# The second attention's products as plain f32 matmuls, its weights kept as loaded

## The chip, the cores and the metric

The kernel runs on one core of a Trainium2 chip, as one program. Its time is the device time in microseconds of that core; three runs gave 1747.93, 1748.57 and 1749.28 us, a median of 1748.57 us. Engines: TensorE (PE; its weight loads are listed apart as PEld), VectorE (DVE), ScalarE (ACT), GpSimd (POOL), SyncE (SP), which only issues DMAs.

## What is computed

The model has four layers on `x` of 8 batches x 256 tokens x 256 features: cross-attention, a routed feed-forward layer (8 experts, one each token), a second cross-attention, a second routed layer (two experts each token), and a tail of two more attentions and two dense layers. The change lies in the second attention and in the stage of the first experts, beside which its weights are loaded. That attention is, with b batches, n = 256, 16 heads of 64 and a causal mask:

```python
def _L1_xattn_ref(q, k, v, w_q, w_k, w_v, w_o):
    ...
    qh = (q @ w_q.T).reshape(b, n, H, D_K).transpose(0, 2, 1, 3)
    kh = (k @ w_k.T).reshape(b, n, H, D_K).transpose(0, 2, 1, 3)
    vh = (v @ w_v.T).reshape(b, n, H, D_V).transpose(0, 2, 1, 3)
    scores = jnp.einsum('bhid,bhjd->bhij', qh, kh) / math.sqrt(D_K)
    causal = jnp.tril(jnp.ones((n, n), dtype=bool))
    scores = jnp.where(causal[None, None], scores, -jnp.inf)
    attn = jax.nn.softmax(scores, axis=-1)
    out = jnp.einsum('bhij,bhjd->bhid', attn, vh)
    out = out.transpose(0, 2, 1, 3).reshape(b, n, H * D_V)
    return out @ w_o.T
```

Here q is the normalised x, k and v are the context. All is float32.

## The kernel before

Stages follow each other with a barrier between them: first attention, gates and dispatch, first experts (`expert_tiles` with tag `f0_`, 23 tiles of 128 tokens), second attention (`attention1`), gates and dispatch, second experts (39 tiles), tail.

**Precision.** The operands of four kinds of product of the second attention (the projections of queries, keys and values, the scores, the output projection) are held as two halves in the type fp32r: high is the value cast to fp32r, low is the value minus high. One product is then three matmuls, high x high, low x high, high x low, added up in PSUM (`three`, line 798, with `PASSES`; for the scores the loop at line 866). Transposes (`turn`), the product with V (`values`) and all of the experts use f32 operands directly. An f32 matmul that isn't a transpose stands in the trace as two MATMUL records, an fp32r matmul as one; the type in the name's row reads f32 for both, so it is the line that tells them apart: L802 and L869 are fp32r, L816, L1599, L1609, L231 and L303 are f32.

**Units and steps.** The second attention is written as units of one pair of heads: 8 units a batch, 64 in all. Every engine runs the same list of steps; in step n TensorE transposes the probabilities of unit n-4 (`turn`, L843), makes the scores of unit n-2 (`scores`: four bf16 matmuls that put in the mask, L862, then the products, L869), at every fourth step the V projection for 8 heads (`project_values`, 512 columns), at some steps the turn of a normalised batch (`turn_rows`, L904) or the router (`route`, L916), then a quarter of an output tile (`output`, unit n-10), the product with V of unit n-5 (`values`, L816) and last the query and key projection of unit n (`project`). The order on each queue is the order of this loop; semaphores order the engines.

**Tiles in the array.** In `scores` the two heads of a unit lie in partitions 0 to 63 and 64 to 127, so the two matmuls (i = 0, 1) use one half of the array's rows each; in `values` each writes one half of its columns. The other products use the array whole.

**The halves.** Weights: `split_weights` (L665) loads each of the four (1 MB) into `a1_raw` with a DMA of POOL's queue during the first experts and makes high and low there, one piece behind each gather of a tile's rows (L680, L692, L695). Context and x: `split(b)` runs on ACT (L951, L953) and then POOL (L1172, L1174), once a batch. Queries and keys: ACT makes high out of PSUM (`parts`, L1000), DVE low (L1107). Attention output: DVE both (L1060, L1062).

In `attention1` the names are: `a_src` the halves of x and context, `a_qk` those of a unit's queries and keys, `a_work` probabilities, `a_ps` PSUM, `xt` the turned x. `f_w` are expert weights, `f_xg` gathered rows.

Of the kernel before, what the change touches and what calls it, by code (L numbers as in the profile page):

```python
# [664 lines left out]
def split_weights(nc, ctx, io):  # L665

    H64 = H * D1
    names = ("wq", "wk", "wv", "wo")
    shapes = ([P, DK, H64], [P, DK, H64], [P, DK, H64], [P, H64 // P, D])
    high = [ctx.enter_context(nc.sbuf_tensor("a1_%s_high" % n, s, F32R)) for n, s in zip(names, shapes)]  # L670
    low = [ctx.enter_context(nc.sbuf_tensor("a1_%s_low" % n, s, F32R)) for n, s in zip(names, shapes)]
    raw = [ctx.enter_context(nc.sbuf_tensor("a1_raw%d" % n, [P, DK * H64], F32)) for n in range(2)]
    FIRST = 4

    def beside(pool, i, loaded, made):

        def load(n):
            if n >= 2:
                pool.wait_ge(made, 4 * (n - 1))
            pool.dma_start(raw[n % 2][:, :].rearrange("p (a n) -> p a n", a=shapes[n][1]),  # L680
                           io["a1_" + names[n]].rearrange("k p n -> p k n")).then_inc(loaded, 16)

        if i in (1, 2):
            load(i - 1)
        if FIRST <= i < FIRST + 16:
            n, step = divmod(i - FIRST, 4)
            cols = slice(step // 2 * H64, (step // 2 + 1) * H64)
            h, l = (t[:, :, :].rearrange("p a n -> p (a n)")[:, cols] for t in (high[n], low[n]))
            if step == 0:
                pool.wait_ge(loaded, 16 * (n + 1))  # L690
            if step % 2 == 0:
                pool.tensor_copy(h, raw[n % 2][:, cols]).then_inc(made, 1)  # L692
            else:
                pool.wait_ge(made, 4 * n + step)
                pool.tensor_tensor(l, raw[n % 2][:, cols], h, ALU.subtract).then_inc(made, 1)  # L695
            if step == 3 and n < 2:
                load(n + 2)
    return high, low, beside


def attention1(nc, top, x, xt, io, consts, weights, ys, dest, share, router):
# [10 lines left out]
    PASSES = ((0, 0), (1, 0), (0, 1))  # L712
# [3 lines left out]
    with top.stage() as ctx:  # L716
        def sb(name, shape, dt=F32):
            return ctx.enter_context(nc.sbuf_tensor("a1_" + name, shape, dt))

        high, low = weights  # L720
        wq, wk, wv, wo = ((h[:, :, :], l[:, :, :]) for h, l in zip(high, low))
        ctx_raw = sb("ctx_raw", [P, 2, DK, S])
        src = sb("src", [P, 2, 2, 2, DK, S], F32R)
        qk = sb("qk", [P, 2, 2, 2, S], F32R)
# [10 lines left out]
        o = [sb("o_" + n, [P, 2 * U, S], F32R) for n in ("high", "low")]  # L735
# [3 lines left out]
        (ctx_in0, ctx_in1, src_high, src_split, qk_proj, v_proj, qk_high, qk_low,  # L739
         v_out, s_ready, max_done, bias_done, exp_done, recip_done, shares_done, t_ready, t_out0, t_out1, pv_done,  # L740
         o_high, o_low, wo_ready, resid_done, half_set, added, parts_done, stats2, stats3, root_chain, root2, root3,
         norm2, norm3, turned2, turned3, out2, out3, routed, logits_out, stored) = (
             top.semaphore("a1_" + n) for n in (
                 "ctx_in0", "ctx_in1", "src_high", "src_split",
                 "qk_proj", "v_proj", "qk_high", "qk_low", "v_out", "s_ready",
                 "max_done", "bias_done", "exp_done", "recip_done", "shares_done", "t_ready", "t_out0", "t_out1",
                 "pv_done", "o_high", "o_low", "wo_ready", "resid_done", "half_set", "added", "parts_done", "stats2",
# [3 lines left out]
        ctx_in = (ctx_in0, ctx_in1)  # L751
# [23 lines left out]
        def _(sp):  # L775
            def load(b):
                if b >= 2:
                    sp.wait_ge(src_split, 2 * (b - 1))
                sp.dma_start(ctx_raw[:, b % 2, :, :], io["ctxT"][b].rearrange("(k p) s -> p k s", p=P)
                             ).then_inc(ctx_in[b % 2], 16)  # L780
# [16 lines left out]
        def _(pe):  # L797
# [8 lines left out]
            def values(u):  # L806
# [5 lines left out]
                if u >= 1:  # L812
                    pe.wait_ge(o_low, upto(u - 1))
# [130 lines left out]
        def _(act):  # L944
# [58 lines left out]
            for n in steps:  # L1003
# [13 lines left out]
                if is_unit(n):  # L1017
                    parts(n)
# [1696 lines left out]
```

## Time and profile before

| | us |
|---|---|
| median of three runs | 1748.57 |
| profiled execution | 1752.61 |
| its span, first to last instruction | 1750.7 |
| TensorE busy (matmuls) | 1485.2, 85% of the span |
| VectorE busy | 841.1, 48% |
| ScalarE busy | 523.7, 30% |
| GpSimd busy | 447.2, 26% |
| mean granted TensorE clock | 0.927 of full speed |

All durations are of the profiled execution; it was 4.0 us longer than the median of the runs, 1.9 us of it outside the span. The shares are averages over stages of different kinds, so the sections below go by stretches: the first experts run from about 345 to 521 us, the second attention from about 523 to 960 us.

### The profile page before, as it was taken

What the parts mean: (1) busy time and instruction counts of PE and PEld (TensorE: products, weight loads), DVE (VectorE), ACT (ScalarE), POOL (GpSimd) and SP (SyncE); (2) the same over time, 40 slices, a digit from 0 to 9 for tenths busy, and PEclk for the clock granted to TensorE, in tenths of its full rate; (3) what the DMA queues carried; (4) which work ended last, traced back from release to release, by engine and by line L of the source; (5) the groups of instructions that cost most, each with busy time, mean ns of one, the idle gap of its engine ahead of it and who ended that gap; (6) DMA issues with size and microseconds to landing.
All of it is one profiled execution on the core that took longest, in us unless ns stands there. A gap on an engine that the chain in (4) does not pass through costs nothing. (4 is left out here: it accounts for less than half of the span.)

```text
span 1750.7 us, 31837 instructions
## 1 busy us (share of the span) xinstructions
PE 1485.2 (85%) x11282; PEld 1288.4 (74%) x11282; DVE 841.1 (48%) x2319; ACT 523.7 (30%) x1300; POOL 447.2 (26%) x699
## 2 busy tenths in 40 slices
PE   3688998399986999999996399999999978985675
PEld 2466665289975788888885399999999966864564
DVE  3667773322213766666665511111111126876996
ACT  0233333022213444545442011111111112334553
POOL 2213211133304343434322100000000026640222
PEclk8799999599997999999998599999999989997888
DMA  5746430476311000000000444144327141100000
GB/s 124 124 69 107 89 50 14 159 271 205 124 39 36 9 7 19 20 13 19 8 7 13 157 168 168 36 156 170 119 99 285 49 132 55 61 7 1 13 12 25
DMA packets 94860, 141.90 MB, mean 81 GB/s; under 512 B 10208, under 2 KB 77280, under 8 KB 94624
## 3 DMA queue, kind: packets, MB, share of 16 engines
q1 hardware_dynamic: 75920, 106.42, 20.0%
q0 software_dynamic: 8672, 24.91, 5.8%
q10 hardware_dynamic: 10160, 9.18, 1.5%
q8 instruction: 62, 1.02, 0.2%
q14 instruction: 46, 0.38, 0.1%
HBM read 113.22 MB, written 14.42 MB: 73 GB/s over the span
## 5 line engine op out<-in xcount | busy, mean ns | idle before, releaser
L1599 PEld LDWEIGHTS f_ph<-f_xgT,f_w 128*128 128x128 f32 x3232 | 373.7, 193 | 10.7 <-DMA f_w<-in_f_w 4.3
L1599 PE MATMUL f_ph<-f_xgT,f_w 128*128 128x128 f32 x3232 | 375.0, 277 | 5.5 <-DMA f_w<-in_f_w 4.0
L1609 PE MATMUL f_py<-f_w,f_hT 128*128 128x256 f32 x992 | 224.4, 379 | 0.0
L1609 PEld LDWEIGHTS f_py<-f_w,f_hT 128*128 128x128 f32 x992 | 183.6, 190 | 22.7 <-issue 0.2
L1572 POOL DMA_INDIRECT f_xg<-normed_x,order x62 | 59.5, 959 | 498.2 <-PE f_px L1588 463.6
L1673 DVE TENSOR_TENSOR f_hT<-f_ph,f_gate_o 128x512 f32<-128x512 f32 x78 | 54.0, 692 | 262.9 <-ACT f_gate_o L1635 262.9
L983 ACT ACTIVATE a_work<-a_ps,a_bias 128x128 f32<-128x128 f32 (+1 forms) x256 | 104.3, 420 | 171.9 <-issue 86.7
L1183 POOL TENSOR_TENSOR a_work<-a_work,a_recip 128x256 f32<-128x256 f32 (+1 forms) x128 | 103.1, 827 | 148.0 <-DVE a_recip L1102 147.0
L1635 ACT ACTIVATE f_gate_o<-f_ph 128x512 f32<-128x512 f32 x78 | 46.6, 597 | 295.2 <-PE f_ph L1599 295.1
L571 DVE CUSTOM_DVE_ANT_0 a_shut_s<-a_ps,a_neg 128x256 f32<-128x256 f32 x256 | 93.1, 420 | 52.0 <-PE a_ps L246 51.6
L485 ACT ACTIVATE a_pT<-a_ps 128x1024 f32<-128x1024 f32 x64 | 65.6, 1025 | 123.2 <-PE a_ps L246 123.2
L1107 DVE TENSOR_TENSOR a_qk<-a_ps,a_qk 128x512 fp32r<-128x512 f32 x64 | 44.3, 692 | 96.8 <-ACT a_qk L1000 96.8
L1680 DVE TENSOR_SCALAR f_hT<-f_ph,f_b 128x128 f32<-128x128 f32 x92 | 25.9, 345 | 89.6 <-PE f_ph L1599 89.6
L2492 POOL TENSOR_TENSOR f_sq<-f_s,f_magic 128x1024 bf16<-128x1024 f32 x16 | 30.3, 1893 | 138.8 <-DVE f_s L2388 138.8
L1084 DVE TENSOR_REDUCE a_top_s<-a_ps 128x2 f32<-128x256 f32 (+1 forms) x128 | 64.2, 544 | 2.6 <-PE a_ps L869 2.6
L1641 ACT ACTIVATE f_hT<-f_ph,f_b 128x128 f32<-128x128 f32 x92 | 26.4, 369 | 121.4 <-PE f_ph L1599 121.3
L869 PE MATMUL a_ps<-a_qk 64*128 64x256 f32 x768 | 62.6, 296 | 0.0
L802 PE MATMUL a_ps<-a_src,a_wq_high 128*128 128x256 f32 x256 | 58.4, 310 | 4.5 <-POOL a_src L1174 4.3
L1686 DVE COPY f_yg<-f_py 128x256 f32<-128x256 f32 x39 | 16.6, 425 | 93.4 <-PE f_py L1609 93.4
L843 PE MATMUL a_ps<-ident,a_work 128*128 128x128 f32 x384 | 53.2, 275 | 7.9 <-POOL a_work L1183 3.6
L432 POOL TENSOR_SCALAR a_ve<-a_mv 128x2 f32<-128x2 f32 x16 | 3.1, 191 | 214.3 <-DVE a_mv L526 191.2
L816 PE MATMUL a_ps<-a_work,a_V 128*64 128x128 f32 x768 | 56.0, 281 | 1.8 <-issue 1.6
(320 smaller groups left out, 2929.6 us busy)
## 6 DMA issues: line engine op xcount, KB each, us to landing
f_w<-in_f_w SPq DMA_DIRECT2D x70, 1024.0 KB, 7.3
sorted_y<-f_yg ACTq DMA_DIRECT2D x62, 128.0 KB, 1.7
a_qs<-a_part SPq DMA_DIRECT2D x48, 128.0 KB, 4.0
a_ks<-a_part POOLq DMA_DIRECT2D x48, 128.0 KB, 6.4
normed_x<-a_xn SPq DMA_DIRECT2D x16, 256.0 KB, 2.1
x<-in_x SPq DMA_DIRECT2D x8, 256.0 KB, 5.4
a_mask<-in_mask SPq DMA_DIRECT2D x8, 256.0 KB, 6.8
a_maskT<-in_maskT SPq DMA_DIRECT2D x8, 256.0 KB, 7.9
```

What stands on the lines that cost most here:

```text
L485: act.activation(pT[:, u // 2 % 2, 2 * (u % 2):2 * (u % 2) + 2, :, :].rearrange("p j t n -> p j (t n)"), ps[:, ST:ST + 2, :], ACT.Exp, sca ...
L571: a = dve.tensor_tensor_reduce(out=shut_s[:, j, t, :], in0=ps[:, bank(m) + j, t * S:(t + 1) * S], in1=neg[:, m // U % 3, t, :], scale=1.0, ...
L802: mm = pe.matmul(out, left[a][c], right[b][c], start=start and i == 0, stop=stop and i == len(todo) - 1)
L816: mm = pe.matmul(o_ps[i * W:(i + 1) * W, block, :], V[:, c, h + i, :], pT[:, s, i, (c + block) * P:(c + block + 1) * P], start=(c == 0), s ...
L869: mm = pe.matmul(ps[:, SB + 2 * s + i, t * S:(t + 1) * S], qk[r, s, a, 0, t * P:(t + 1) * P], qk[r, s, b, 1, :], start=False, stop=(n == l ...
L983: act.activation(prob[:, s, i, t * P:(P if t == 0 else TRI)], ps[:, SB + 2 * s + i, t * S:(t * S + P * (t + 1))], ACT.Exp, bias=bias[:, s, ...
L1084: dve.tensor_reduce(top_s[:, s, t, :], ps[:, SB + 2 * s:SB + 2 * s + 2, t * S:t * S + P * (t + 1)], AX.X, ALU.max).then_inc(max_done, 1)
L1183: pool.tensor_tensor(part, part, recip[:, s, t, :].unsqueeze(2).to_broadcast([P, 2, P * (t + 1)]), ALU.mult).then_inc(shares_done, 1)
L1572: pool.indirect_dma_start(xg[:, i % 2, :], None, xs, bass.IndirectOffsetOnAxis(ap=order[:, i:i + 1], axis=0)).then_inc(x_ready[i % 2], 16)
L1599: mm = pe.matmul(ph[:, q, n, f * P:(f + 1) * P], w[:, s, k, (q * FQ + f) * P:(q * FQ + f + 1) * P], xgT[:, s, k, :], start=(k == 0), stop= ...
L1609: mm = pe.matmul(py[:, s, 0:D], hT[:, s, f, :], w2[:, s, f, :], start=(f == 0), stop=(f == FT - 1))
L1673: dve.tensor_tensor(hT[:, s, q * FQ:(q + 1) * FQ, :].rearrange("p f n -> p (f n)"), ph[:, q, 1, :], gate_o[:, q, :], ALU.mult).then_inc(h_ ...
```

## The change

`split_weights` becomes `kept_weights`: the four weights are loaded once each by POOL's queue into f32 tiles, behind the gathers of tiles 3, 7, 11 and 15, and nothing is cast or subtracted. In the attention every product is one f32 matmul in place of three fp32r ones. The two score products are also cut to the causal columns: 128 for the first 128 queries, 256 for the others. The context is read from its own tile (three buffers), x from `xt`. The splits on ACT and POOL are gone; queries and keys leave PSUM in one DVE copy, the attention output in one DVE copy.

```diff
+        if i % 4 == 3 and i // 4 < len(kept):
+            name = list(kept)[i // 4]
+            pool.dma_start(kept[name][:, :, :], io["a1_" + name].rearrange("k p n -> p k n")).then_inc(loaded, 16)
...
-            def three(out, left, right, start=True, stop=True):
-
-                todo = [(a, b, c) for a, b in PASSES for c in range(len(left[0]))]
-                for i, (a, b, c) in enumerate(todo):
-                    mm = pe.matmul(out, left[a][c], right[b][c], start=start and i == 0,
-                                   stop=stop and i == len(todo) - 1)
-                return mm
...
-                    mm = three(ps[:, OB, t * S:(t + 1) * S],
-                               [[a[:, m // U % 2 * U + c, t * P:(t + 1) * P]] for a in o], [[w[:, c, :]] for w in wo],
-                               start=(c == 0), stop=(c == U - 1))
+                    mm = pe.matmul(ps[:, OB, t * S:(t + 1) * S], o[:, m // U % 2 * U + c, t * P:(t + 1) * P], wo[:, c, :],
+                                   start=(c == 0), stop=(c == U - 1))
...
-                for t in range(TB):
-                    for n, (a, b) in enumerate(PASSES):
-                        for i in range(2):
-                            r = slice(i * W, (i + 1) * W)
-                            mm = pe.matmul(ps[:, SB + 2 * s + i, t * S:(t + 1) * S],
-                                           qk[r, s, a, 0, t * P:(t + 1) * P], qk[r, s, b, 1, :], start=False, stop=(n == len(PASSES) - 1),
-                                           skip_group_check=True)
+                pe.wait_ge(qk_out, upto(u))
+                for t in range(TB):
+                    for i in range(2):
+                        r = slice(i * W, (i + 1) * W)
+                        mm = pe.matmul(ps[:, SB + 2 * s + i, t * S:t * S + (t + 1) * P], qk[r, s, 0, t * P:(t + 1) * P],
+                                       qk[r, s, 1, 0:(t + 1) * P], start=False, stop=True, skip_group_check=True)
...
             def project(u):
-                slot, c0 = u // U % 2, u % U
+                b, c0 = u // U, u % U
                 if u % U == 0:
-                    pe.wait_ge(src_split, upto(u // U, 2))
+                    pe.wait_ge(ctx_in[b % 3], 16 * (b // 3 + 1))
+                    pe.wait_ge(out2, b + 1)
...
-                for which, w in enumerate((wq, wk)):
-                    mm = three(ps[:, QK, which * S:(which + 1) * S],
-                               [[a[:, c, c0 * P:(c0 + 1) * P] for c in range(DK)] for a in w],
-                               [[src[:, slot, which, a, c, :] for c in range(DK)] for a in range(2)])
+                for which, (w, src) in enumerate(((wq, xt[:, :, b * S:(b + 1) * S]), (wk, ctxT[:, b % 3, :, :]))):
+                    for c in range(DK):
+                        mm = pe.matmul(ps[:, QK, which * S:(which + 1) * S], w[:, c, c0 * P:(c0 + 1) * P], src[:, c, :],
+                                       start=(c == 0), stop=(c == DK - 1))
...
-                    three(ps[:, SB + t, :],
-                          [[src[:, slot, 1, a, c, t * P:(t + 1) * P] for c in range(DK)] for a in range(2)],
-                          [[w[:, c, half * 512:(half + 1) * 512] for c in range(DK)] for w in wv]
-                          ).then_inc(v_proj, 1)
+                    for c in range(DK):
+                        mm = pe.matmul(ps[:, SB + t, :], ctxT[:, slot, c, t * P:(t + 1) * P],
+                                       wv[:, c, half * 512:(half + 1) * 512], start=(c == 0), stop=(c == DK - 1))
+                    mm.then_inc(v_proj, 1)
...
-                dve.tensor_copy(o[0][:, s, :].rearrange("p (t n) -> p t n", n=P), o_ps).then_inc(o_high, 1)
-                dve.wait_ge(o_high, upto(u))
-                dve.tensor_tensor(o[1][:, s, :].rearrange("p (t n) -> p t n", n=P), o_ps,
-                                  o[0][:, s, :].rearrange("p (t n) -> p t n", n=P), ALU.subtract).then_inc(o_low, 1)
+                dve.tensor_copy(o[:, s, :].rearrange("p (t n) -> p t n", n=P), o_ps).then_inc(o_out, 1)
...
             def parts(u):
                 s = u % 2
-                dve.wait_ge(qk_high, upto(u))
-                dve.tensor_tensor(qk[:, s, 1, :, :].rearrange("p a n -> p (a n)"), ps[:, QK, :],
-                                  qk[:, s, 0, :, :].rearrange("p a n -> p (a n)"), ALU.subtract).then_inc(qk_low, 1)
+                dve.wait_ge(qk_proj, upto(u))
+                if u >= 2:
+                    dve.wait_ge(s_ready, upto(u - 2))
+                dve.tensor_copy(qk[:, s, :, :].rearrange("p a n -> p (a n)"), ps[:, QK, :]).then_inc(qk_out, 1)
```

On TensorE, one step in the middle of the attention stands so before, from the transposes to the query and key projection (L802 is the line of `three`):

```order
L843 MATMUL a_ps<-ident,a_work 128x128 x6
L862 MATMUL a_ps<-tri,identb 128x128 x4
L869 MATMUL a_ps<-a_qk 128x256 x12
L802 MATMUL a_ps<-a_wo_high,a_o_high 128x256
L802 MATMUL a_ps<-a_wo_high,a_o_low 128x256
L802 MATMUL a_ps<-a_wo_low,a_o_high 128x256
...
L816 MATMUL a_ps<-a_work,a_V 64x128 x6
L802 MATMUL a_ps<-a_src,a_wq_high 128x256 x2
L802 MATMUL a_ps<-a_src,a_wq_low 128x256 x2
L802 MATMUL a_ps<-a_src,a_wq_high 128x256 x2
L802 MATMUL a_ps<-a_src,a_wk_high 128x256 x2
```

The same step of the changed kernel (`project` is line 847, `scores` 834, `output` 795 there):

```order
L809 MATMUL a_ps<-ident,a_work 128x128 x6
L828 MATMUL a_ps<-tri,identb 128x128 x4
L834 MATMUL a_ps<-a_qk 128x128 x2
L834 MATMUL a_ps<-a_qk 128x256 x2
L795 MATMUL a_ps<-a_wo,a_o 128x256 x2
L783 MATMUL a_ps<-a_work,a_V 64x128 x6
L847 MATMUL a_ps<-xt,a_wq 128x256 x2
L847 MATMUL a_ps<-a_ctxT,a_wk 128x256 x2
```

The order of the kinds of work is the same. The projection has 4 matmuls where it had 12, the output 2 where it had 6, the scores 4 where they had 12, two of these of half the columns.

On POOL, at the start of the first experts, before (gathers of tiles 0 to 7 and what stands between them):

```order
L1572 DMA f_xg<-normed_x,order 128x256 x2
L680 DMA a_raw<-in_a_wq 128x2x1024
L1572 DMA f_xg<-normed_x,order 128x256 [waits f0_turned]
L680 DMA a_raw<-in_a_wk 128x2x1024
L1572 DMA f_xg<-normed_x,order 128x256 [waits f0_turned] x2
L692 CAST a_wq_high<-a_raw 128x1024 [waits f0_beside_in]
L1572 DMA f_xg<-normed_x,order 128x256 [waits f0_turned]
L695 TENSOR_TENSOR a_wq_low<-a_raw,a_wq_high 128x1024 [waits f0_beside_made]
```

The same place in the changed kernel:

```order
L1500 DMA f_xg<-normed_x,order 128x256 x2
L1500 DMA f_xg<-normed_x,order 128x256 [waits f0_turned] x2
L675 DMA a_wq<-in_a_wq 128x2x1024
L1500 DMA f_xg<-normed_x,order 128x256 [waits f0_turned] x4
L675 DMA a_wk<-in_a_wk 128x2x1024
```

The first weight's load has moved from behind the second gather to behind the fourth, the second's from behind the third to behind the eighth; the third's and fourth's stand behind the 12th and the 16th.

## Rows read from the trace of the kernel before

**Rows 1.** Busy time by stretch; columns: window, busy of each engine, granted clock, DMA share, GB/s.

```profile
353.00:378.00 25.00, 24.75 (x163) 22.51 (x162) 5.16 (x17) 4.58 (x15) 7.92 (x7) 1.00 0.89 295
...
535.00:540.00 5.00, 0.72 (x4) 0.69 (x4) 0.00 (x0) 1.63 (x3) 3.54 (x4) 0.50 0.18 52
...
600.00:900.00 300.00, 293.66 (x2743) 256.53 (x2742) 201.31 (x481) 146.65 (x523) 118.98 (x183) 1.00 0.04 13
```

**Rows 2.** Timeline of TensorE, one step and the next; start us, length us, then the instructions.

```profile
605.35 0.39 PE L802 MATMUL a_ps<-a_wo_high,a_o_high 128*128 128x256 f32 x1
...
606.26 0.88 PE L816 MATMUL a_ps<-a_work,a_V 128*64 128x128 f32 x12
607.07 0.51 PE L802 MATMUL a_ps<-a_src,a_wq_high 128*128 128x256 f32 x2
...
608.61 0.82 PE L843 MATMUL a_ps<-ident,a_work 128*128 128x128 f32 x6
609.26 0.39 PE L862 MATMUL a_ps<-tri,identb 128*128 128x128 bf16 x4
609.58 0.98 PE L869 MATMUL a_ps<-a_qk 64*128 64x256 f32 x12
610.49 1.20 PE L802 MATMUL a_ps<-a_wv_high,a_src 128*128 128x512 f32 x4
...
613.34 0.28 PE L802 MATMUL a_ps<-a_wo_high,a_o_high 128*128 128x256 f32 x1
```

**Rows 3.** Timeline of TensorE in the first experts.

```profile
502.47 3.62 PE L1609 MATMUL f_py<-f_w,f_hT 128*128 128x256 f32 x16
505.93 3.73 PE L1599 MATMUL f_ph<-f_xgT,f_w 128*128 128x128 f32 x32
509.50 0.38 PE L1588 MATMUL f_px<-ident,f_xg 128*128 128x128 f32 x2
```

**Rows 4.** Timeline of TensorE in the first attention.

```profile
155.54 1.99 PE L231 MATMUL a_ps<-a_wv,a_ctxT 128*128 128x256 f32 x8
157.47 0.85 PE L303 MATMUL a_ps<-a_pT,a_V 128*32 128x256 f32 x12
```

**Rows 5.** Timeline of all engines where the second attention starts.

```profile
535.06 0.60 ACT L957 ACTIVATE xt<-a_ps 128x512 f32<-128x512 f32 x1 [18.66 <-PE a_ps L904]
...
537.99 1.26 POOL L1174 TENSOR_TENSOR a_src<-xt,a_src 128x512 fp32r<-128x512 f32 x1
...
539.31 0.58 PE L802 MATMUL a_ps<-a_src,a_wq_high 128*128 128x256 f32 x1 [4.28 <-POOL a_src L1174]
```

**Rows 6.** Waits of TensorE, 540 to 945 us: total us, times, longest.

```profile
PE a_ps L862 <- ACT xt L957: 4.5, 8, 1.5
PE a_ps L843 <- POOL a_work L1183: 3.6, 8, 0.9
PE a_ps L843 <- DVE a_o_low L1062: 3.4, 3, 1.3
PE a_ps L904 <- DVE a_xn L1051: 2.8, 6, 1.6
```

**Rows 7.** Groups by line: busy us, mean ns, idle before.

```profile
L1062 DVE TENSOR_TENSOR a_o_low<-a_ps,a_o_high 128x256 fp32r<-128x256 f32 x64 | 27.2, 424 | 2.2
L1000 ACT ACTIVATE a_qk<-a_ps 128x512 fp32r<-128x512 f32 x64 | 38.9, 607 | 29.5 <-PE a_ps L802 29.3
```

**Rows 8.** Timelines of POOL, SP and TensorE in the first experts.

```profile
347.41 0.78 POOL L680 DMA_DIRECT2D a_raw<-in_a_wk  x1
352.60 0.98 POOL L1572 DMA_INDIRECT f_xg<-normed_x,order  x1 [4.42 <-PE f_px L1588]
...
353.66 0.38 SPq L1545 DMA_DIRECT2D f_w<-in_f_w  x1
...
386.32 0.75 POOL L680 DMA_DIRECT2D a_raw<-in_a_wv  x1 [0.30 <-POOL a_wq_low L695]
...
395.32 0.94 PE L1599 MATMUL f_ph<-f_xgT,f_w 128*128 128x128 f32 x6 [2.20 <-DMA f_w<-in_f_w]
```

**Rows 9.** Waits of TensorE in the first experts, 366 to 535 us.

```profile
PE f_ph L1599 <- DMA f_w<-in_f_w: 4.0, 3, 2.2
```

More of the change, by code:

```diff
@@ L662, in _, with kept_weights, beside @@
                     take_out(i, 1)
-def split_weights(nc, ctx, io):
+def kept_weights(nc, ctx, io):
     H64 = H * D1
[L668 to L698, printed above, removed]
+    shapes = {"wq": [P, DK, H64], "wk": [P, DK, H64], "wv": [P, DK, H64], "wo": [P, H64 // P, D]}
+    kept = {n: ctx.enter_context(nc.sbuf_tensor("a1_" + n, shape, F32)) for n, shape in shapes.items()}
+    def beside(pool, i, loaded):
+        if i % 4 == 3 and i // 4 < len(kept):
+            name = list(kept)[i // 4]
+            pool.dma_start(kept[name][:, :, :], io["a1_" + name].rearrange("k p n -> p k n")).then_inc(loaded, 16)
+    return kept, beside
 def attention1(nc, top, x, xt, io, consts, weights, ys, dest, share, router):
@@ L718, in sb @@
             return ctx.enter_context(nc.sbuf_tensor("a1_" + name, shape, dt))
[L720 to L724, printed above, removed]
+        wq, wk, wv, wo = (weights[n] for n in ("wq", "wk", "wv", "wo"))
+        ctxT = sb("ctxT", [P, 3, DK, S])
+        qk = sb("qk", [P, 2, 2, S])
         V = sb("V", [P, TB, H, W])
@@ L965, in _ @@
             rows_turned(0, turned2, out2)
-            split(0)
             def turned(u):
@@ L1014, in _ @@
                 if behind(n, BEHIND) is not None:
-                    act.wait_ge(src_split, 2 * (behind(n, BEHIND) + 1))
+                    act.wait_ge(qk_proj, upto((behind(n, BEHIND) + 1) * U - 1))
                     rows_turned(behind(n, BEHIND), turned3, out3)
-                if is_unit(n):
-                    parts(n)
-                if in_front(n, 4) is not None:
-                    split(in_front(n, 4))
         @block.vector
@@ L1190, in _ @@
             gather(1)
-            split(0)
             for n in steps:
@@ L1200, in _ @@
                     root(behind(n, 2 * U + 2), mv3, stats3, rstd3, norm3, root3)
-                if in_front(n, 4) is not None:
-                    split(in_front(n, 4))
 def chained(engine, sem):
@@ L1575, in _ @@
                 if beside:
-                    beside(pool, i, beside_in, beside_made)
+                    beside(pool, i, beside_in)
+            if beside:
+                pool.wait_ge(beside_in, 16 * 4)
         @block.tensor
```

63 lines of the change are left out of this document (19 added, 44 removed).

## The prediction

> **What bounds the kernel now.** The change touches two stages, so I read the busy times by stretch first [rows 1]. In 300 us in the middle of the second attention TensorE's matmuls are busy for 293.66 us at a granted clock of 1.00; DVE has 201.31, ACT 146.65, POOL 118.98. So there TensorE sets the pace, and what the others do costs only where it makes TensorE wait. Next the waits of TensorE: from 540 to 945 us the four largest add up to 14.3 us, about two a batch of 0.4 us each and some longer ones in the first and last units [rows 6]. Then the timeline of one step [rows 2], whose blocks follow without a gap: output 605.35 to 606.26 (0.91 us), product with V 0.81, projection 607.07 to 608.61 (1.54), transposes 0.65, mask 0.32, scores 609.58 to 610.49 (0.91). That is 5.14 us a unit; at every fourth step the V projection adds 2.85 us (610.49 to 613.34). What the change does to these blocks is the answer.
>
> **What a product costs in each form.** In the projection of before, 12 fp32r matmuls of 256 columns take 1.54 us [rows 2], 0.12 each with about 0.1 at the start. An f32 product has two records. In the first experts 16 records of 256 columns run from 502.47 to 505.93, 0.216 us each, and 32 of 128 columns from 505.93 to 509.50, 0.11 each [rows 3]. So one f32 product of 256 columns costs 2 x 0.216 = 0.43 us, three fp32r products 3 x 0.12 = 0.36. Plain f32 has fewer instructions, but more time in the array.
>
> Where the array changes between whole and halves, time goes too. In the first attention 8 f32 records stand between a product on half rows and one on quarter columns, and take 155.54 to 157.47 = 1.93 us [rows 4]; 8 x 0.216 is 1.73, so both changes together cost 0.20, one about 0.10. The changed kernel changes layout at the same places as the old one.
>
> **TensorE, block by block.**
> - Projection: 4 products, 8 records, 1.73 + 0.10 (one change ahead of it) = 1.83 us, against 1.54: +0.29.
> - Output: 2 products, 4 records, 0.86 + 0.20 = 1.06, against 0.91: +0.15.
> - Scores: 4 products on half the rows, two side by side. No row shows f32 on half rows. fp32r does run side by side: 12 records in 0.91 us [rows 2] are 6 x 0.12 + 0.20, not 12 x 0.12. f32 on half columns does too: the 12 records of the product with V take 0.81 us, and one after another they would take 12 x 0.11 = 1.3. I take f32 on half rows as side by side: two slots of 128 columns and two of 256, 2 x 0.11 + 2 x 0.216 + 0.20 = 0.85 against 0.91: -0.06. One after another it would be 4 x 0.11 + 4 x 0.216 + 0.20 = 1.50: +0.59. If the two weight loads a slot fill up the short slots alone, these double: +0.16.
> - These three: 64 units x (0.29 + 0.15 - 0.06) = 64 x 0.38 = **+24.3 us**.
> - V projection: 4 products of 512 columns, 8 records. No row has f32 with 512 columns; from 128 to 256 the record went from 0.11 to 0.216, so I take 0.43: 8 x 0.43 + 0.10 = 3.54 against 2.85, +0.69, in 16 places **+11.0 us**. From below, a record can hardly take less than the fp32r matmul of 512 columns does now (2.85 / 12 = 0.24): 8 x 0.24 + 0.10 = 2.0, -0.83, in all -13; from above, 0.47 a record, +16.
>
> The Trainium skill, in "TensorE: Matmul & The Clock Gate", section "Back-to-back issue gap", puts a sustained stream of matmuls of 512 columns at about 131 ns each. By that, with two such matmuls for one f32 record, the 8 records would take 2.1 us, the block 2.2, and this term would be -10 us in place of +11. The trace doesn't agree where it can be compared: 12 fp32r matmuls of 512 columns took 2.85 us, 240 ns each.
>
> **What goes off the other engines.**
> - At the start of the attention, x is turned at 535.06 + 0.60 = 535.66, and TensorE starts its first projection at 539.31, when the last split on POOL is done [rows 5]. These splits go; the first projection needs only the turned x and the context: **-3.6 us** (0 if it then waits for something else). The granted clock is 0.50 there [rows 1], and the first microseconds run at half speed in either kernel; that the start comes sooner changes this by some 1.5 us either way.
> - Waits in the steady part: transposes for POOL's shares (3.6 us in 8), mask for ACT's copy of x (4.5 in 8), turned rows for DVE (2.8 in 6) [rows 6]. Each step gives the others 0.4 us more, ACT has 0.61 less a unit (the copy of queries and keys, [rows 7]) and POOL two subtractions of 1.26 less a batch. The two short kinds should go, the longer ones of the first units in part: **-5 us** of these 10.9 (between 0 and -10.9).
> - At the end, with no projections left, TensorE waits for DVE's second half of the output (3.4 us in 3) [rows 6]. That operation, 0.42 us [rows 7], is gone: 3 x 0.42 = **-1.3 us**. The output blocks before these waits are on the path and stay counted.
> - DVE's new copy of queries and keys waits for TensorE instead of for ACT. Behind it on DVE's queue stand the transposes' copy and the maxima of the next step. It is ready as soon as the projection ends, sooner than the subtraction that it replaces, and DVE is two thirds busy: 0. If that cover were gone, the projection at the end of the next step would wait.
> - SP's load of a batch's context now waits for the end of the projections two batches ahead of it, so it has a whole batch's time before its use: 0.
>
> **The first experts.** TensorE is busy 24.75 of 25 us from 353 to 378, and the DMA engines 0.89 [rows 1]; three experts' weights, 2 MB each, arrive there one after another. Before, the second attention weight was issued at 347.41, ahead of this stretch. Now the first is issued behind the fourth gather, 352.60 + 0.98 = 353.6, together with the expert load of 353.66 [rows 8]. 1 MB at the 295 GB/s of this stretch is 3.6 us; part of it goes into slack: **+2 us** (0 to +3.5). The second comes at 383.7 where the third was issued at 386.32 before, ahead of a 2.2 us wait for expert weights [rows 8, 9]: I leave that wait as it is. POOL's casts and subtractions there ran beside a full TensorE, and no wait is put down to them: 0.
>
> **Sum.** 24.3 + 11.0 - 3.6 - 5 - 1.3 + 2 = **+27.4 us**. The profiled execution goes from 1752.61 to 1780.0. It stands 4.0 above the median of the runs, so the median goes from 1748.57 to **1776.0 us**.
>
> **The rivals.**
> - *Score pairs one after another* (f32 on half rows doesn't overlap): +0.65 more a unit, 64 x 0.65 = +42, 1818 us. For: no row shows the form. Against: fp32r on half rows and f32 on half columns both overlap. 7%.
> - *Short score slots bound by their two weight loads*: 64 x 0.22 = +14, 1790 us. For: two full-width loads a slot of 0.11, where the product with V loads half as many columns. Against: fp32r slots of 0.12 hold two full loads. 13%.
> - *Records of 512 columns as fast as fp32r ones*: 24 us less, 1752 us. For: no row of f32 with 512 columns. Against: f32 doubles from 128 to 256 columns, and nothing suggests that it stops. 3%. (By the Trainium skill's figure above it would be 21 less, 1755 us.)
> - *Not slower: an f32 record here costs what an fp32r matmul costs.* Then the cut in instructions is a cut in time, and the change doesn't trade passes for passes. In units of 256 columns the changed blocks hold 64 x (8 + 4 + 3) + 16 x 16 = 1216 slots; at 0.12 in place of 0.216 they are 117 us shorter, and the kernel ends near 1659 us. It decides from 27.4 / 1216 = 0.023 less a slot, at 0.193 us. For: from the names alone the matmuls look alike, and there are 8 where there were 12. Against: every f32 row of whole array with 256 columns gives 0.216 [rows 3, 4], also in the other attention. 4%.
> - The forecast: 73%.
>
> **Range and chances.** In the forecast's own case the small terms may go to their ends: all waits gone (-5.9), nothing lost in the first experts (-2), clock 1.5 either way; or no waits gone (+5), +1.5 in the experts, no gain at the start (+3.6). They won't all go one way: 1766 to 1785. The 13% of short slots lie at 1790 with a spread of a few us, and I take them in: 1766 to 1793. Outside are the score pairs, the two fast cases and the tails. A difference of 0.2%, 3.5 us, is about what a measurement of this kernel can tell from none. Faster by more: 0.04. Within: 0.02 (the 512-column case at its edge). Slower: 0.94.
>
> **What would show it.** In the profile after: the projection block at 1.83 us and its records 0.216 apart; the output block at 1.06; scores at 0.85 (1.07 or 1.50 by the rivals); V projection at 3.5; the first projection under 0.2 us behind the copy of x; waits of TensorE on POOL and ACT near nothing; a batch of 8 units about 4.4 us longer in matmul blocks (8 x 0.38 + 2 x 0.69). I am wrong if f32 records here are closer than 0.2 us, or if the attention still ends before 965 us.

## The result and the profile after

| | us |
|---|---|
| before, median of four runs | 1748.92 (1747.93 to 1752.84) |
| after, median of four runs | 1770.56 (1770.18 to 1772.53) |
| ratio, 95% interval | 1.0121 (1.0103 to 1.0138) |
| profiled execution of after, its span | 1770.48, 1768.6 |

The change made the kernel slower by 1.2%, 21.6 us between the medians. The forecast was 27.4 us more, 1776.0 us, with a range of 1766 to 1793.

The busy times of the whole page first. TensorE has 704 matmul records fewer and 34 us more to do; every other engine has less:

```profile
PE 1519.3 (86%) x10578; PEld 1261.9 (71%) x10578; DVE 805.9 (46%) x2255; ACT 485.2 (27%) x1220; POOL 398.5 (23%) x667
```

The same 300 us of the second attention as in [rows 1], and the same 25 us in the first experts, which lie 8.5 us later in that stage here because it starts sooner; columns as there:

```profile
353.00:378.00 25.00, 21.47 (x139) 19.79 (x138) 3.52 (x11) 4.19 (x14) 1.89 (x2) 0.93 0.70 235
...
600.00:900.00 300.00, 299.67 (x2073) 219.48 (x2070) 163.75 (x405) 111.77 (x439) 97.14 (x158) 1.00 0.04 13
```

In these 300 us of the attention TensorE has no idle time left (293.66 of 300 before, 299.67 now). In the first experts it went the other way: 24.75 of 25 us before, 21.47 now.

The timeline of TensorE in the steady part answers to [rows 2]:

```profile
702.10 0.93 PE L834 MATMUL a_ps<-a_qk 64*128 64x128 f32 x8
702.95 1.13 PE L795 MATMUL a_ps<-a_wo,a_o 128*128 128x256 f32 x4
704.01 0.88 PE L783 MATMUL a_ps<-a_work,a_V 128*64 128x128 f32 x12
704.82 1.13 PE L847 MATMUL a_ps<-xt,a_wq 128*128 128x256 f32 x4
705.79 1.03 PE L847 MATMUL a_ps<-a_ctxT,a_wk 128*128 128x256 f32 x4
706.65 0.82 PE L809 MATMUL a_ps<-ident,a_work 128*128 128x128 f32 x6
707.31 0.39 PE L828 MATMUL a_ps<-tri,identb 128*128 128x128 bf16 x4
707.62 0.93 PE L834 MATMUL a_ps<-a_qk 64*128 64x128 f32 x8
708.48 3.70 PE L858 MATMUL a_ps<-a_wv,a_ctxT 128*128 128x512 f32 x8
712.02 1.03 PE L795 MATMUL a_ps<-a_wo,a_o 128*128 128x256 f32 x4
```

Read the starts, not the lengths, since the lengths overlap: scores 707.62 to 708.48 = 0.86 us, output 702.95 to 704.01 = 1.06, projection 704.82 to 706.65 = 1.83, V projection 708.48 to 712.02 = 3.54. Forecast were 0.85, 1.06, 1.83 and 3.54.

A V projection stands at every fourth step, so every second one marks a batch of 8 units. Before and after, three marks each:

```profile
659.36 0.97 PE L802 MATMUL a_ps<-a_wv_high,a_src 128*128 128x512 f32 x3
...
709.36 1.20 PE L802 MATMUL a_ps<-a_wv_high,a_src 128*128 128x512 f32 x4
...
759.36 1.20 PE L802 MATMUL a_ps<-a_wv_high,a_src 128*128 128x512 f32 x4
```

```profile
655.74 3.70 PE L858 MATMUL a_ps<-a_wv,a_ctxT 128*128 128x512 f32 x8
...
761.22 3.70 PE L858 MATMUL a_ps<-a_wv,a_ctxT 128*128 128x512 f32 x8
```

The period was 50.00 and is 52.74 (with the mark at 708.48 above): +2.74. The four blocks, added up over the undisturbed steps of one batch, give +4.38: projection 2.32, output 1.16, V projection 1.32 (2.87 to 3.54 each, from start to start), scores -0.42. The rest, 1.64 us a batch, is time that TensorE waited before and doesn't now.

The start of the attention answers to [rows 5]:

```profile
533.27 0.60 ACT L912 ACTIVATE xt<-a_ps 128x512 f32<-128x512 f32 x1 [18.69 <-PE a_ps L869]
...
534.01 2.05 PE L847 MATMUL a_ps<-xt,a_wq 128*128 128x256 f32 x4 [0.78 <-ACT xt L912]
```

The first projection follows the turned x by 0.14 us, where it was 3.65. The waits of TensorE from 540 to 945 us, as in [rows 6], in total, times and longest:

```profile
PE a_ps L828 <- ACT xt L912: 1.3, 1, 1.3
PE a_ps L809 <- DVE a_o L1002: 0.6, 1, 0.6
PE a_ps L809 <- POOL a_work L1114: 0.3, 1, 0.3
```

By stage, in the two profiled executions (an experts' stage from its first matmul to its last; the others from the start of their first matmul to the start of the next stage's first):

| | before | after |
|---|---|---|
| start of the span and first attention (code unchanged) | 326.8 | 318.8 |
| gates and dispatch (unchanged) | 18.7 | 18.2 |
| first experts | 174.5 | 181.2 |
| second attention, from its first turned rows | 429.1 | 441.3 |
| second gates, dispatch and experts (unchanged) | 460.6 | 461.7 |
| tail, to the end of the span (unchanged) | 327.1 | 333.5 |

(14.0 us lie between the first experts and the second attention in either kernel.) The unchanged stages differ by several us from one execution to the next: over all kernels here the first attention took 316.7 to 326.8 us, and before's profiled execution is the longest. Between these two executions -8.0, -0.5, +1.1 and +6.4 come to -1.0. What the change did is +6.7 in the first experts and +12.2 in the attention, 18.9 us together; the other 2.7 of the 21.6 between the medians can't be given to a stage.

### The profile page after: what moved, and what is told of

Its sections match the earlier page's. It is cut to its first block and busy times, and to the rows that moved or that the text cites. A ratio compares the mean times of both kernels' runs of the same rounds, so it can differ in the third digit from the quotient of the medians.

```text
span 1768.6 us, 30245 instructions
## 1 busy us (share of the span) xinstructions
PE 1519.3 (86%) x10578; PEld 1261.9 (71%) x10578; DVE 805.9 (46%) x2255; ACT 485.2 (27%) x1220; POOL 398.5 (23%) x667
## 5 line engine op out<-in xcount | busy, mean ns | idle before, releaser
L1048 DVE COPY a_qk<-a_ps 128x512 f32<-128x512 f32 x64 | 44.2, 691 | 82.6 <-PE a_ps L847 82.6
L847 PE MATMUL a_ps<-xt,a_wq 128*128 128x256 f32 x256 | 73.1, 408 | 0.8 <-ACT xt L912 0.8
L795 PE MATMUL a_ps<-a_wo,a_o 128*128 128x256 f32 x256 | 69.1, 394 | 0.5 <-DVE a_o L1002 0.5
L847 PE MATMUL a_ps<-a_ctxT,a_wk 128*128 128x256 f32 x256 | 66.6, 383 | 0.0
L1002 DVE COPY a_o<-a_ps 128x256 f32<-128x256 f32 x64 | 27.1, 424 | 82.2 <-PE a_ps L783 82.0
L926 ACT ACTIVATE a_work<-a_ps 128x384 f32<-128x384 f32 x64 | 31.4, 491 | 110.7 <-PE a_ps L809 110.7
L858 PE MATMUL a_ps<-a_wv,a_ctxT 128*128 128x512 f32 x128 | 60.0, 611 | 0.0
```

The source lines that it names most:

```text
L795: mm = pe.matmul(ps[:, OB, t * S:(t + 1) * S], o[:, m // U % 2 * U + c, t * P:(t + 1) * P], wo[:, c, :], start=(c == 0), stop=(c == U - 1))
L847: mm = pe.matmul(ps[:, QK, which * S:(which + 1) * S], w[:, c, c0 * P:(c0 + 1) * P], src[:, c, :], start=(c == 0), stop=(c == DK - 1))
L858: mm = pe.matmul(ps[:, SB + t, :], ctxT[:, slot, c, t * P:(t + 1) * P], wv[:, c, half * 512:(half + 1) * 512], start=(c == 0), stop=(c == ...
```

## The experiments

"Period" is one batch of the second attention, read as above; "attention" and "experts" are the stages of the table, each from one profiled execution.

| kernel | median | ratio to before, 95% | period | attention | experts |
|---|---|---|---|---|---|
| before | 1748.92 | | 50.00 | 429.1 | 174.5 |
| after | 1770.56 | 1.0121 (1.0103 to 1.0138) | 52.74 | 441.3 | 181.2 |
| e1_late | 1764.55 | 1.0096 (1.0076 to 1.0116) | 52.74 | 440.8 | 173.1 |
| e2_side | 1777.09 | 1.0175 (1.0147 to 1.0203) | 53.33 | 452.0 | 181.0 |
| e7_full | 1781.18 | 1.0175 (1.0149 to 1.0201) | 54.41 | 454.9 | 180.2 |
| e3_nosplit | 1749.0 | 0.9996 (0.9983 to 1.001) | 50.07 | 428.5 | 173.5 |
| e5_dve_both | 1749.08 | 0.9979 (0.996 to 0.9997) | 49.40 | 422.4 | 178.2 |
| e6_act_only | 1730.19 | 0.9875 (0.984 to 0.991) | 48.20 | 412.3 | 174.7 |
| e8_cut | 1749.03 | 0.9981 (0.9963 to 1.0) | 49.98 | 428.6 | 175.5 |
| e4_mixed | 1726.15 | 0.9885 (0.9859 to 0.9911) | 47.97 | 409.1 | 175.1 |
| e9_best | 1724.82 | 0.9853 (0.9821 to 0.9884) | 47.97 | 408.3 | 176.0 |
| e11_act_copy | 1724.4 | 0.9855 (0.9833 to 0.9877) | 47.83 | 407.3 | 174.8 |

Ratios are each against runs of before made beside them, whose medians were 1748.07 us for e1 to e4, 1750.41 for e5, e6, e8 and e9, and 1750.64 for e7 and e11. Medians of different groups can therefore be compared only to about 2.5 us.

### Where the weights are loaded

e1_late is the changed kernel with its four weights loaded behind the gathers of tiles 11 to 14 of the first experts.

```diff
-        if i % 4 == 3 and i // 4 < len(kept):
-            name = list(kept)[i // 4]
+        if 11 <= i < 11 + len(kept):
+            name = list(kept)[i - 11]
```

> The changed kernel with the four weight loads issued behind the gathers of tiles 11, 12, 13 and 14, where few expert weights are on their way, in place of 3, 7, 11 and 15. Theory (the load beside the dense stretch of expert weights delays these, and the waits bring the clock down): TensorE's waits for expert weights in the first experts fall from 6.5 us to about 3, the two stretches of half clock near 358 and 392 us go, the stage from its first product to its last takes 175 us in place of 181, and the kernel 1764 to 1766 us. Rival (the 6.7 us that the stage grew are luck of the run, or come from POOL's queue): the stage stays at 178 to 181 us and the kernel at 1770 to 1771.

The medians are 6.0 us apart, 5.2 when each is taken against before's runs beside it. The runs of the two kernels don't overlap (1763.77 to 1768.34 against 1770.18 to 1772.53), though the intervals of the ratios just do. The first experts are 8.1 us shorter in the profile. The changed kernel's own timeline shows what stood there. The attention weight is issued 0.11 us ahead of an expert load, and TensorE then waits for expert weights 2.70 us, where before's longest such wait was 2.20:

```profile
344.99 0.79 POOL L675 DMA_DIRECT2D a_wq<-in_a_wq  x1
...
345.10 0.38 SPq L1473 DMA_DIRECT2D f_w<-in_f_w  x1
...
357.17 5.02 PE L1529 MATMUL f_ph<-f_xgT,f_w 128*128 128x128 f32 x28 [2.70 <-DMA f_w<-in_f_w]
...
391.28 2.08 PE L1529 MATMUL f_ph<-f_xgT,f_w 128*128 128x128 f32 x13 [2.14 <-DMA f_w<-in_f_w]
```

Its busy times by stretch, just behind these two waits:

```profile
358.40:361.80 3.40, 3.40 (x19) 3.40 (x17) 0.00 (x0) 1.14 (x4) 0.00 (x0) 0.51 0.98 333
392.50:395.90 3.40, 3.40 (x18) 3.40 (x17) 0.00 (x0) 1.14 (x4) 0.00 (x0) 0.50 1.07 375
```

TensorE's waits ahead of these matmuls, from 335 to 535 us, in the changed kernel and then in e1_late (the profile names no releaser for the ones called "issue", but they stand at the same kind of place, ahead of the first product with a new block of weights):

```profile
PE f_ph L1529 <- DMA f_w<-in_f_w: 6.5, 4, 2.7
PE f_ph L1529 <- issue: 0.8, 1, 0.8
```

```profile
PE f_ph L1529 <- issue: 1.7, 2, 0.9
PE f_ph L1529 <- DMA f_w<-in_f_w: 0.9, 1, 0.9
```

and e1_late's busy times there:

```profile
353.00:378.00 25.00, 24.19 (x166) 22.25 (x165) 5.49 (x19) 5.75 (x20) 3.44 (x4) 1.00 0.76 243
386.00:400.00 14.00, 13.11 (x94) 12.14 (x93) 1.98 (x6) 2.67 (x9) 0.94 (x1) 1.00 0.93 314
```

So the placement of the loads costs 5 to 6 us of the kernel's time. In the stage the parts add up: the waits are 7.3 us against 4.0 before ([rows 9], where none is called "issue"), +3.3, and two stretches of 3.4 us stand at the lower of the clock's two levels, 1.2 GHz, which lose some 1.7 us each (the 32 records behind the first wait take from 357.17 to 362.47, 5.30 us, where 32 such records take 3.57 in [rows 3]); together +6.7, as measured. Against e1_late (2.6 us of waits, neither stretch) it is 4.7 + 3.4 = 8.1, again as measured. With the loads elsewhere the slow stretches and most of the waits are gone. e1_late moves all four loads at once, so it doesn't say which of them did how much; the 2.14 us wait has its like in before (2.20), where the clock stayed up.

### Which wait hid the cost in the attention

Three theories for the 1.64 us of waits a batch that the change took away: (A) the splits of x and context on ACT and POOL; (B) more time a step for the others, whatever they do; (C) the split of queries and keys, whose second half on DVE waits for the first on ACT, with the rest of DVE's queue behind it.

e2_side gives the changed kernel stand-ins for the removed side work: ACT and POOL pieces, the second DVE pass over the output, an ACT copy that DVE's waits for. Their results are used by nobody.

```diff
+            def parts(u):
+                act.wait_ge(qk_proj, upto(u))
+                act.wait_ge(side_qk, u)
+                act.activation(side[:, 2, :], wk[:, 0, 0:512], ACT.Copy).then_inc(side_qk, 1)
...
+                dve.wait_ge(side_qk, upto(u))
```

> The changed kernel with the old side work put back on scratch tiles, at its old places in each queue: on ACT a copy of 512 columns a unit and two a batch, on POOL two subtractions a batch, on DVE a second pass over the attention output and the wait for ACT ahead of the copy of queries and keys. TensorE's instructions are as in the changed kernel. Theory B (the longer steps of TensorE cover what used to make it wait): a batch stays at 52.7 us, the kernel at 1770 to 1774 us, 1 to 2 us of it for DVE's second pass at the end. Theory A (the waits went because ACT and POOL have less to do): about 1.5 us a batch comes back, a batch takes 54.2 us and the kernel 1781 to 1784 us.

Neither theory's number came: the batch takes 53.33 us, between 52.7 and 54.2. The attention is 10.7 us longer than in the changed kernel: 5.5 up to the sixth V projection (659.36 us in before), 2.7 in the five batches behind it at 0.59 or less each, 2.4 at the end. The kernel's median rose by less, 6.5 us. DVE's waits for ACT are back, 600 to 850 us:

```profile
DVE a_qk L1072 <- ACT a_side L933: 51.7, 29, 2.1
```

So with all the old side work in place, the longer steps of f32 products alone still keep 1.05 of the 1.64 us a batch; at the start they keep less. (B) is a large part of the answer in the steady part, and not the whole.

e3_nosplit takes before and lets all batches use the halves of the first one, so that the splits of x and context drop out of seven batches.

```diff
-                slot, c0 = u // U % 2, u % U
+                slot, c0 = 0, u % U
...
-                if in_front(n, 4) is not None:
-                    split(in_front(n, 4))
```

> The kernel before, without the splits of x and context for batches 1 to 7 on ACT and POOL (leaves out these batches' own operands: every batch projects from batch 0's). TensorE's instructions are those of before. Theory A (the splits' time on ACT and POOL is what makes TensorE wait): a batch goes from 50.0 to 48.7 to 49.2 us, the kernel to 1738 to 1742 us. Theory B (only longer steps help; POOL's square roots and ACT's copy of turned rows are still there): a batch stays at 49.6 to 50.0 us, the kernel at 1745 to 1749 us.

Nothing came of it: ratio 0.9996, and the waits of TensorE from 560 to 945 us keep their places:

```profile
PE a_ps L844 <- POOL a_work L1183: 3.2, 7, 0.9
PE a_ps L863 <- ACT xt L959: 2.9, 7, 0.4
```

Theory A is out. What POOL and ACT were waited for in [rows 6] were the shares of the probabilities and the copy of x, and these were late for another reason.

e5_dve_both and e6_act_only take the chain apart. In e5 DVE makes both halves of queries and keys; in e6 ACT makes high and DVE does nothing (the low halves stay zero). e6 takes away DVE's wait and its 0.69 us of work together, so e5 is needed beside it. First e5:

```diff
-                act.activation(qk[:, s, 0, :, :].rearrange("p a n -> p (a n)"), ps[:, QK, :], ACT.Copy
-                               ).then_inc(qk_high, 1)
...
+                dve.tensor_copy(qk[:, s, 0, :, :].rearrange("p a n -> p (a n)"), ps[:, QK, :]).then_inc(qk_high, 1)
```

And e6:

```diff
-                dve.wait_ge(qk_high, upto(u))
-                dve.tensor_tensor(qk[:, s, 1, :, :].rearrange("p a n -> p (a n)"), ps[:, QK, :],
-                                  qk[:, s, 0, :, :].rearrange("p a n -> p (a n)"), ALU.subtract).then_inc(qk_low, 1)
```

> The kernel before, queries and keys split wholly on DVE (high, then low, 0.69 us each), ACT has no part in it. TensorE as before. Theory C (what makes TensorE wait is that DVE's queue stands behind the split of queries and keys, so that the maxima and with them exp, shares and transposes come late; it reaches the maxima 1.3 us after the projection in either form): a batch stays at 49.7 to 50.3 us, the kernel at 1745 to 1751 us. Theory D (it is ACT's 0.61 us a unit that delay its own exp and copies): the waits go, a batch is 48.6 us, the kernel 1732 to 1738 us.

> The kernel before, where ACT makes the high half of queries and keys as before and DVE does nothing with them; the low half is zero, set once (leaves out the low halves of queries and keys). TensorE as before. Theory C: DVE's queue is free, the waits go, a batch is 48.4 to 48.7 us, the kernel 1730 to 1736 us. Theory D: ACT has as much to do as before, a batch stays near 50, the kernel at 1744 to 1749 us.

Before's own timeline of DVE shows the chain, and its waits of DVE from 600 to 900 us the sum:

```profile
604.51 0.69 DVE L1107 TENSOR_TENSOR a_qk<-a_ps,a_qk 128x512 fp32r<-128x512 f32 x1 [2.03 <-ACT a_qk L1000]
605.12 0.55 DVE L1075 COPY a_work<-a_ps 128x384 f32<-128x384 f32 x1
605.67 0.99 DVE L1084 TENSOR_REDUCE a_top_s<-a_ps 128x2 f32<-128x256 f32 x2
```

```profile
DVE a_qk L1107 <- ACT a_qk L1000: 64.1, 48, 2.0
```

DVE stood up to 2.0 us in front of the subtraction, with the copy of the turned probabilities and the maxima behind it, 64 us in 300, while it counted as two thirds busy. By the order of the steps late maxima make late exponentials on ACT, late shares on POOL, and then TensorE waits for those. In e6 the same view reads:

```profile
DVE a_o_high L1064 <- PE a_ps L818: 68.3, 50, 3.3
DVE a_work L1079 <- PE a_ps L845: 39.6, 40, 1.4
```

DVE now waits for TensorE alone, and TensorE's short waits for POOL and for ACT's copy of x are gone from e6; the period falls from 50.00 to 48.20, a little below theory C's range, with exactly the same matmuls. ACT's copy is untouched, so its time was not what counted, but how long DVE's queue is held behind the projection. In e5 DVE waits no longer for ACT, but its two operations take 2 x 0.69 us, as long as ACT's 0.61 and DVE's 0.69 did. TensorE's wait for POOL stays:

```profile
PE a_ps L843 <- POOL a_work L1177: 2.5, 6, 0.9
```

e5's period, 49.40, lies between the two theories, 0.3 below C's range and 0.8 above D's 48.6: a third of the gain of e6 comes without DVE's queue being free sooner, and no run shows by what. The larger part is theory C's: a single operation for queries and keys, not two in a row, takes the waits away.

### What the causal cut is worth in each form

In the changed kernel half of the score slots have 128 columns. e7_full gives it full slots of 256, as below; e8_cut makes the opposite edit in before (`t * S:t * S + (t + 1) * P` for `t * S:(t + 1) * S`, and the keys cut alike).

```diff
-                        mm = pe.matmul(ps[:, SB + 2 * s + i, t * S:t * S + (t + 1) * P], qk[r, s, 0, t * P:(t + 1) * P],
-                                       qk[r, s, 1, 0:(t + 1) * P], start=False, stop=True, skip_group_check=True)
+                        mm = pe.matmul(ps[:, SB + 2 * s + i, t * S:(t + 1) * S], qk[r, s, 0, t * P:(t + 1) * P],
+                                       qk[r, s, 1, :], start=False, stop=True, skip_group_check=True)
```

> The changed kernel with the score products of the first 128 queries on all 256 columns, as the kernel before had them. The f32 record goes with its columns: two slots go from 0.11 to 0.216 us, the scores block from 0.856 to 1.07 us, 64 x 0.21 = +13.6 us, the kernel at 1783 to 1785 us against 1770.6. If waits still cover part, 1778 to 1782.

> The kernel before with one edit: the fp32r score products of the first 128 queries take 128 columns in place of 256. If an fp32r slot goes with its columns, three slots of 0.12 become 0.06, the scores block 0.73 in place of 0.91, 64 x 0.17 = -11 us, the kernel at 1735 to 1739 us. If the two weight loads of a slot set it, the block stays near 0.88 and the kernel at 1745 to 1748 us.

Timelines of TensorE, of e7_full and of e8_cut:

```profile
713.37 1.14 PE L834 MATMUL a_ps<-a_qk 64*128 64x256 f32 x8
714.43 1.98 PE L858 MATMUL a_ps<-a_wv,a_ctxT 128*128 128x512 f32 x4
```

```profile
703.14 0.96 PE L869 MATMUL a_ps<-a_qk 64*128 64x128 f32 x12
704.03 1.19 PE L802 MATMUL a_ps<-a_wv_high,a_src 128*128 128x512 f32 x4
```

With f32 the full slots make the block 1.06 us instead of 0.86, the period 1.67 longer (54.41), 8 x 0.21, and the attention 13.6 longer, as expected; the kernel's median rose by 10.6 only, below the expected 1783 to 1785 us. With fp32r the block stays at 0.89 (0.91 before) although half of its records have half the columns, and the kernel shows no gain beyond noise. A short fp32r slot takes (0.89 - 0.20 - 3 x 0.12) / 3 = 0.11 us, as long as an f32 one. So the cut helps where the records are f32 (0.11 against 0.216), and hardly in fp32r.

### A version that beats both

e4_mixed keeps before's three passes for the three whole-array products and takes from the change only the scores: queries and keys in f32, one copy on DVE, causal cut.

```diff
-        qk = sb("qk", [P, 2, 2, 2, S], F32R)
+        qk = sb("qk", [P, 2, 2, S])
...
-                    for n, (a, b) in enumerate(PASSES):
...
+                        mm = pe.matmul(ps[:, SB + 2 * s + i, t * S:t * S + (t + 1) * P], qk[r, s, 0, t * P:(t + 1) * P],
+                                       qk[r, s, 1, 0:(t + 1) * P], start=False, stop=True, skip_group_check=True)
```

> The kernel before with only the scores changed: one f32 product on the causal columns, queries and keys leave PSUM in one DVE copy, ACT has no part in it; projections and output stay three fp32r products of halves. From the blocks of the changed kernel: scores 0.856 us in place of 0.908, 64 x 0.052 = -3.3 us. ACT has 0.61 us less a unit. Theory A (less side work takes waits away): another 0.5 to 1 us a batch, the kernel at 1736 to 1741 us, faster than both. Theory B (only longer steps do): 1744 to 1747 us.

Ratio 0.9885, 1726.15 us: faster than either theory had it. Two of its steady-state marks:

```profile
663.85 1.21 PE L802 MATMUL a_ps<-a_wv_high,a_src 128*128 128x512 f32 x4
...
711.82 1.21 PE L802 MATMUL a_ps<-a_wv_high,a_src 128*128 128x512 f32 x4
```

47.97 a batch: 2.03 less than before, of which the score blocks give 8 x 0.052 = 0.4 us and the waits the rest, 1.6. It also prices the rest of the change. In the profiles after's attention is 32.2 us longer than e4_mixed's. Projections, output and V in f32 are 8 x (2.32 + 1.16 + 1.32) = 38.4 of it, the sooner start is -3.5, and 2.7 us less waiting in after makes up the rest. The first experts are 6.1 us longer. The medians are 44.4 us apart; what these two stages don't hold lies in stages that both kernels share.

e9_best adds to e4_mixed a split of the context ahead of the x that it needn't wait for, and later weight loads; e11_act_copy moves e9's copy of queries and keys from DVE to ACT. e9:

```diff
-            split(0)
+            split_x(0)
```

where `split_ctx(0)` stands ahead of the wait for x, and e11:

```diff
+                act.activation(qk[:, s, :, :].rearrange("p a n -> p (a n)"), ps[:, QK, :], ACT.Copy).then_inc(qk_low, 1)
...
-                dve.tensor_copy(qk[:, s, :, :].rearrange("p a n -> p (a n)"), ps[:, QK, :]).then_inc(qk_low, 1)
```

> The mixed form (f32 scores on the causal columns, one DVE copy, projections and output in three fp32r products) with two more edits: the first batch's context is split on ACT and POOL ahead of its x, and the third and fourth weights are loaded behind the gathers of tiles 11 and 15 in place of 7 and 11. From the rows: the first projection 1.3 to 1.8 us sooner, up to 2 us less waiting in the first experts; against the mixed form's 1726 us, 1722 to 1724 us. Rival: POOL's wait for the late loads delays a gather, and the gain is gone: 1725 to 1727 us.

> The improved mixed form (its first projection sooner) with one edit: queries and keys leave PSUM in one copy on ACT instead of on DVE. Theory C (DVE's queue, held until queries and keys are out, sets when exp and transposes come): DVE is free sooner, the first batch and the ends get 2 to 4 us shorter, a batch stays at 47.7 to 48.0 us, the kernel 1720 to 1724 us. Rival (ACT's 0.61 us a unit now delay its own exp as much): waits of about 0.5 to 1 us a batch come, the kernel 1728 to 1733 us.

In e9 the first projection comes 1.6 us earlier (3.81 us from the first turned rows, 5.40 in e4). The later loads gave nothing, the experts took 176.0 against 175.1. Neither kernel can be told from e4_mixed by its time: 1726.15, 1724.82, 1724.4, their runs overlapping; both gains that were expected, of 2 to 4 us, stay unproven. That e11 is no slower (a batch takes 47.83 us, against 47.97) says that it doesn't matter which engine does the single copy.

## Why the prediction had the sign right and 5.8 us too much

- **Price of an f32 product: right.** All four blocks came out within 0.01 us of the forecast, the two unseen forms among them: f32 on half rows runs side by side, and an f32 record of 512 columns takes 0.43 us. By the Trainium skill ("TensorE: Matmul & The Clock Gate", "Back-to-back issue gap": about 131 ns for a matmul of 512 columns in a sustained stream) two of them would be 0.26 us; the trace doesn't agree. Sum of the blocks 8 x 4.38 = +35.0 us, where the working had 35.3. The rivals on score pairs, on short slots and on cheap records are all refuted by the same rows.
- **Start of the attention: right.** -3.6 forecast, 3.65 less 0.14 = 3.5 measured.
- **Waits in the steady part and at the end: the term that was mis-sized.** -5 and -1.3 were forecast. The attention grew by 12.2 us; 35.0 for blocks less 3.5 at the start would be 31.5, so the waits gave back about 19.3. They can be followed by stretch. From the first projection (539.31 before, 534.01 after) to the sixth V projection (659.36 and 655.74) it is 120.05 and 121.73 us, +1.7, where the blocks there (21 projections, 20 of scores, 11 of output, 5 of V) are +9.9: 8.3 back in the start-up. From there to the last V projection lie five batches, 249.2 and 263.3 us, +14.2 where the blocks are +21.9: 7.7 back. The rest, 3.3, lies at the end. The start-up, for which the forecast had the longer waits "in part", gave the most.
- **Why even the lower bound, -10.9, was too small.** It was the sum of three rows of waits. The step at 676 us in before shows how such a row counts:

```profile
676.30 0.82 PE L843 MATMUL a_ps<-ident,a_work 128*128 128x128 f32 x6
...
677.54 0.38 PE L862 MATMUL a_ps<-tri,identb 128*128 128x128 bf16 x4 [0.42 <-ACT xt L957]
```

From start to start it is 1.24 us, and the block takes 0.65 where nothing waits (608.61 to 609.26 in [rows 2]): 0.59 us lost, 0.42 shown. The row counts from the modelled end of the last matmul (676.30 + 0.82). Stalls shorter than that tail don't appear at all: at 670.75 us the same block starts 0.24 us late and no wait is listed. [rows 6] has about two waits a batch, of 0.4 us, while the blocks of a batch lose 1.54 us in four places. The bound should have come from the period: 50.0 us a batch less the sum of its undisturbed blocks.
- **The reason given for the waits to go was half of it.** The prediction named less work on ACT and POOL and 0.4 us more a step, and priced DVE's new copy at nothing because DVE was two thirds busy. The first is refuted: e3_nosplit gains nothing without the splits, and in e6_act_only the waits go with ACT's copy in place. The second holds in part: in e2_side the longer steps alone keep 1.05 of the 1.64 us a batch, and 8.6 of the 19.3 in all. The third was wrong: the exchange on DVE takes 1.80 us a batch from before with the same matmuls (e6_act_only), and in e2_side its return, with the rest of the side work, brings 10.7 us back. An operation that waits on a queue costs what stands behind it, and the share of busy time doesn't show that.
- **First experts: mis-sized the other way.** +2 (0 to +3.5) was forecast, +6.7 measured, and in e1_late the stage is 8.1 shorter again. I counted transfer time, and left the later waits as they were. The waits came to +3.3 and the clock fell twice, 3.4 us more, which was not in the sum.
- **The sum.** The profiled pair grew by 17.9 us (1752.61 to 1770.48), against 27.4: 13.0 less from waits, 4.7 more from the experts, 0.2 less from blocks and start, and 1.0 less in stages that weren't changed. The medians grew by 21.6, because before's profiled execution stood 3.7 us above its median and after's at its median.
- **Luck.** The time fell inside the range, but two of its terms fell outside theirs, in opposite directions: the waits gave 19.3 us where "all waits gone" was priced at 12.2, the experts cost 6.7 where 3.5 was the most. Had the experts cost the +2 of the sum, the kernel would have come to about 1766 us, the edge of the range.

A clock that rises sooner has hardly a part in the start-up's 8.3 us. In before it stood at the lower level until 544.5 us, 5.2 us behind the start of the first projection, in after until 539.3, 5.3 us behind it. Before, then after:

```profile
540.00:544.00 4.00, 4.00 (x16) 3.61 (x16) 1.10 (x3) 0.60 (x1) 0.00 (x0) 0.50 0.20 66
545.00:550.00 5.00, 4.73 (x42) 4.20 (x41) 2.90 (x8) 0.93 (x2) 3.23 (x8) 1.00 0.01 2
```

```profile
535.00:539.00 4.00, 4.00 (x9) 2.70 (x8) 1.20 (x3) 0.00 (x0) 0.00 (x0) 0.50 0.11 33
540.00:545.00 5.00, 5.00 (x26) 3.18 (x25) 1.84 (x6) 0.60 (x1) 3.31 (x8) 1.00 0.06 11
```

What stays open: how the 8.3 us divide between the chain over DVE and the longer steps. e2_side brings 5.5 of them back, which speaks for the chain as the larger part, but it put other work back too.

## What to carry to other kernels

Price a change of precision by the array's time for a record of each form, not by the number of instructions: in this kernel three fp32r passes beat one f32 product where 256 or 512 columns use the whole array (0.36 against 0.43 us, 0.72 against 0.86), and lose where the slots are 128 columns short, which was seen on half rows (0.33 against 0.22). To bound what waits can give back, take the period of a repeating stretch less its undisturbed blocks, start to start, not the waits listed. When an operation on a queue waits for another engine, look at what is queued behind it, even on an engine that is a third idle; and put a load that nobody needs soon beside work that isn't itself fed by loads.

## What had not been expected of the hardware

- A score slot of 128 columns on half rows takes 0.11 us in fp32r as in f32, where 256 columns take 0.12 and 0.216.
- Similar waits need not do the same to the clock. In before TensorE waited 2.20 us up to 395.32 [rows 8] and the granted clock stayed at 1.00 there:

```profile
395.00:397.00 2.00, 1.68 (x15) 1.68 (x16) 0.00 (x0) 0.00 (x0) 0.00 (x0) 1.00 1.00 396
397.00:399.00 2.00, 2.00 (x21) 2.00 (x20) 0.00 (x0) 1.14 (x4) 0.00 (x0) 1.00 1.07 379
```

In after it waited 2.14 us up to 391.28, and the clock stood at 0.50 from 392.50 to 395.90. So a forecast that adds waits has to carry a lost 1.7 us for each as a possibility.
